# Attention in an alignment, attention and expert kernel: the exponentials are transposed three heads behind the scores instead of two

### What does this kernel compute?

```python
Q = (xr @ Wq).reshape(B, S, N_HEADS, D_K).transpose(0, 2, 1, 3)
Q = Q.reshape(B, N_GROUPS, HPG, S, D_K)
K = (xr @ Wk).reshape(B, S, N_GROUPS, D_K).transpose(0, 2, 1, 3)
V = (xr @ Wv).reshape(B, S, N_GROUPS, D_K).transpose(0, 2, 1, 3)
scores = jnp.einsum('bghsd,bgtd->bghst', Q, K) / jnp.sqrt(jnp.float32(D_K))
mask = jnp.triu(jnp.full((S, S), -1000000000.0, dtype=scores.dtype), k=1)
attn = jax.nn.softmax(scores + mask, axis=-1)
out = jnp.einsum('bghst,bgtd->bghsd', attn, V)
```

### Which lines change?

The transposes move from two to three steps behind the scores, the copies out of PSUM from three to four, and the value products of four heads from the steps h = 3, 7, 11, 15 to h = 0, 4, 8, 12. ScalarE still copies at odd steps and VectorE at even ones; each now has the heads of the other parity. No buffer and no other step moves.

```diff
@@ ScalarE
-                    if g % 2 == 1 and 3 <= g < B * NH + 3:
-                        evac(g - 3)
+                    if g % 2 == 1 and 4 <= g < B * NH + 4:
+                        evac(g - 4)
@@ TensorE
-                    if 2 <= g < B * NH + 2:
-                        turn(g - 2)
-                    if g % HPG == HPG - 1 and 2 * HPG <= g + 1 <= B * NH + HPG:
-                        pv(g // HPG - 1)
+                    if 3 <= g < B * NH + 3:
+                        turn(g - 3)
+                    if g % HPG == 0 and 2 * HPG <= g <= B * NH + HPG:
+                        pv(g // HPG - 2)
@@ VectorE
-                    if g % 2 == 0 and 3 <= g < B * NH + 3:
-                        evac(g - 3)
+                    if g % 2 == 0 and 4 <= g < B * NH + 4:
+                        evac(g - 4)
```

### Where does the old version spend its time?

One profiled execution on the slowest core, in us unless ns is written; L12 is line 12 of the kernel. 1 busy time (PEld: TensorE's weight loads), 2 busy tenths in 40 slices (PEclk: granted clock), 3 DMA queues, 4 the chain that ended last, 5 costly groups with the idle time before them and its releaser, 6 DMA issues. The chain is left out here.

```text
span 947.2 us, 16072 instructions
## 1 busy us (share of the span) xinstructions
PE 642.6 (68%) x5046; PEld 578.1 (61%) x5046; DVE 535.4 (57%) x1767; ACT 341.4 (36%) x1113; POOL 334.5 (35%) x390
## 2 busy tenths in 40 slices
PE   0710000052788888887875299799999799999994
PEld 0510000031576667666764299799999799999994
DVE  4328887983767676767765235445544444444542
ACT  1310000001466776767764133233333233333331
POOL 4000000006823143333032428846747822325431
PEclk9965555575779999989999599899999899999998
DMA  8153110003710010010011366969397951221221
GB/s 230 42 88 63 29 30 15 14 0 133 222 46 13 12 37 22 12 46 12 12 46 46 108 181 188 289 138 283 76 259 211 275 120 22 35 32 30 67 31 17
DMA packets 84235, 83.68 MB, mean 88 GB/s; under 512 B 43368, under 2 KB 72272, under 8 KB 84048
## 3 DMA queue, kind: packets, MB, share of 16 engines
q0 software_dynamic: 26880, 60.11, 22.8%
q1 hardware_dynamic: 52432, 21.26, 9.8%
q10 hardware_dynamic: 4864, 1.60, 0.7%
HBM read 64.51 MB, written 18.38 MB: 88 GB/s over the span
## 5 line engine op out<-in xcount | busy, mean ns | idle before, releaser
L1054 PE MATMUL bank<-KZ,wsplit 128*128 128x256 f32 x1920 | 255.3, 287 | 15.3 <-POOL wsplit L578 13.8
L1054 PEld LDWEIGHTS bank<-KZ,wsplit 128*128 128x128 f32 x1920 | 242.7, 194 | 17.2 <-issue 17.2
L1428 DVE SCALAR_TENSOR_TENSOR bank<-bank,b2T,X 128x256 f32<-128x256 f32 x160 | 78.9, 493 | 190.1 <-ACT X L826 190.1
L826 ACT ACTIVATE X<-bank,b1T 128x256 f32<-128x256 f32 x160 | 75.8, 474 | 254.7 <-PE bank L1054 252.8
L1069 PE MATMUL bank<-wsplit,QT 128*128 128x256 f32 x960 | 140.8, 286 | 8.2 <-DVE QT L1413 6.0
L1069 PEld LDWEIGHTS bank<-wsplit,QT 128*128 128x128 f32 x960 | 123.5, 188 | 16.9 <-DVE QT L1413 10.1
L993 PE MATMUL bank<-ident,attention 128*128 128x128 f32 x384 | 69.7, 293 | 38.2 <-ACT attention L789 19.8
L867 PE MATMUL bank<-CE,rowin 8*120 8x15 f32 x2 | 0.6, 366 | 136.6 <-DVE align L1164 136.6
L558 POOL DMA_DIRECT2D raw<-in_W x24 | 19.7, 820 | 202.6 <-DVE r L1212 196.4
L982 PE MATMUL bank<-KZ,QT 128*128 128x128 f32 (+1 forms) x256 | 82.6, 347 | 4.7 <-ACT KZ L748 4.7
L867 PEld LDWEIGHTS bank<-CE,rowin 8*120 8x120 f32 x2 | 0.5, 293 | 137.0 <-DVE align L1164 137.0
(11 more groups left out here) (228 smaller groups left out, 1162.3 us busy)
## 6 DMA issues: line engine op xcount, KB each, us to landing
raw<-in_W POOLq DMA_DIRECT2D x24, 1024.0 KB, 6.6
wsplit<-in_W POOLq DMA_DIRECT2D x24, 1024.0 KB, 9.3
X<-expert_rows SPq DMA_DIRECT2D x21, 256.0 KB, 2.7
expert_rows<-padrow SPq DMA_DIRECT2D x8, 260.0 KB, 2.5
X<-in_x SPq DMA_DIRECT2D x8, 256.0 KB, 4.9
dist_skewed<-align SPq DMA_DIRECT2D x4, 512.0 KB
align<-dist_skewed SPq DMA_DIRECT2D x4, 512.0 KB, 6.8
out<-X SPq DMA_DIRECT2D x8, 256.0 KB, 2.1
```

The costliest lines, as they stand in the source:

```text
L826: act.activation(silu[:, f % 2, :], HB[f % 3][:, 0, :], ACT.Silu, bias=b1T[:, e, f:f + 1]).then_inc(s_silu, 1)
L1054: last = pe.matmul(HB[f % 3][:, j, :], w[:, c, o], x[:, c, :], start=(c == 0 and k == 0), stop=(c == 1 and k == 2))
L1428: dve.scalar_tensor_tensor(HB[f % 3][:, 0, :], HB[f % 3][:, 1, :], b2T[:, e, f:f + 1], silu[:, f % 2, :], ALU.add, ALU.mult).then_inc(s_hb, 1)
```

### What were the times without the change?

| | us |
|---|---|
| median of 3 runs | 947.19 |
| the profiled execution: time | 948.97 |
| its span | 947.2 |
| from 290 to 500 us of the span (attention in steady state), 210 us: PE busy | 171.85 |
| the same: DVE busy | 148.94 |
| the same: ACT busy | 147.76 |

### What did the forecast say?

The prediction took TensorE as busiest but not full, idle ahead of the transposes. It summed 947.2 + 1.7 (value products) + 1.3 (late values copy) to about 950 us, no change, range 943.5 to 956 us.

### Faster or slower?

Slower: a run takes 0.75% more time than it did.

The changed kernel took 955.94 us, the median of 10 runs (951.71 to 960.83), beside 948.68 us before (10 runs, 943.9 to 953.03): a ratio of 1.0075, 95% interval 1.0042 to 1.0108. It is slower by about 7 us. The two profiled executions differ by less, 951.0 us of span after 947.2; the one after was granted a slightly higher clock on average (0.867 of full speed beside 0.864).

The account below looks back on a forecast made before the run.

Parts of the forecast that it names:

- The copy that frees a PSUM bank, not the exponentials, ends the transposes' waits: Transposes, 270 to 490 us: waits end with the PSUM copy, which keeps its place; almost none of 29.5 us comes back.
- Value products moved from h = 15 to h = 0: Sequence start: products no longer fill the 0.83 us key wait but cover 0.62 us; 0.24 us in 7 sequences, 1.7 us.
- The last value products of a sequence move behind the projection at h = 3: From h = 3 to h = 4: ScalarE's copy of next values waits, estimated 0.9 us later, at most 5.4 us in 6 sequences.
- Most of that goes into slack: After the late values copy: ScalarE and VectorE slack absorbs most of at most 5.4 us; about 1.3 us reaches TensorE.
- The way to a slower kernel: Late values copy holds back exponentials and Q split in full: 5.4 us, with 1.7 us gives 954 us; slower: chance 0.35.

### Why the prediction named the cause and missed its size

The prediction was 950 us, no change; the kernel took 955.94 us beside 948.68, slower by a clear 0.75% and at the upper edge of the stated range. Of the 5.9 us between the two, 1.5 us lie in the starting point, 947.2 us of three runs in place of 948.68 us of ten. Step by step (h counts the 16 steps of a sequence):

- *The copy that frees a PSUM bank, not the exponentials, ends the transposes' waits, so a third head between them brings nothing.* Right as to the third head: with the value products alone moved and the transposes still two heads behind, the kernel took 957.14 us, as slow as the changed one. Wrong in that almost none of the 29.5 us of those waits would come back: 9.7 us of them went (to 19.8 us). But the kernel without the third head showed 19.2 us, so it is the place of the value products that shortens these waits, and other waits of TensorE grew by as much or more.
- *Value products moved from h = 15 to h = 0 cost about 0.24 us in each sequence.* At full clock the first three steps of a sequence took 3.48 us before and 3.66 us after, 0.18 us more. A part was missing: behind the doubled wait for the keys (about 1.65 us in place of 0.83) TensorE's granted clock fell to half speed in some sequences, and the same steps then took 5.20 us or more, as the last section tells. It is not the main cause: the kernel with three of four value products moved had the same wait and the same falls in its trace, and was not slower (ratio 0.9955).
- *The last value products of a sequence move behind the projection at h = 3, and ScalarE's copy of the next values has to wait for them, an estimated 0.9 us more in 6 sequences, at most 5.4 us.* Right in kind, half in size: counted from the scores of h = 3, the copy began 3.31 us after them before and 5.11 us after them now, 1.80 us later. ScalarE's waits ahead of it grew by 5.6 us in all (7.2 to 12.8), close to the 5.4 us, but that is luck: one of the six waits before was 2.8 us long, in a stretch partly at half speed, and the others 0.88 us each, against 2.14 us in every one of the six now.
- *Most of that goes into slack, about 1.3 us reaches TensorE.* This is the step that failed most. There was no slack in that stretch. The late copy held the copies of Q and K behind it in ScalarE's list, those held VectorE's split of Q (9.0 us of waits in place of none), and VectorE's next entry, the spread row sums, came late for TensorE's transposes, all in a row of engines that each work their list in order. From h = 3 to 6 a sequence took 8.56 us in place of 6.77, 1.79 us more, as much as the copy came late. With a third buffer for the values in the changed kernel it took 7.26 us, 1.30 us less; six times that is 7.8 us, and the kernel as a whole went from 955.94 to 947.8 us, 8.1 us by the medians (5.8 us between runs of like clock). So it is not a quarter of the delay that arrives but most of it, about 1.3 of 1.8 us; the other 0.5 us are the left-out term at the end of this list.
- *The way to a slower kernel*, the delay of the copy reaching TensorE in full, 5.4 us, and 954 us in all, was named, and is what happened. That its figure comes within 2 us is partly luck, as it was added up from half the delay, from 1.7 us for the first steps, and from a starting point that was 1.5 us low.
- A term was left out: at h = 3 the value products also covered TensorE's wait for the transposed rows of x. It now stands about 0.9 us there in each sequence (5.2 us in six), and of the 1.79 us that the stretch from h = 3 to 6 lost, 0.49 us stay with three buffers. In the other direction the steps from h = 6 on took 21.13 us a sequence in place of 21.64, which the sum did not have either; as the kernel before with a third buffer took 21.24 us there with the same work, the gain is between 0.1 and 0.5 us.

The main cause, then: the last value products of a sequence and the copy that overwrites their operand two sequences later share two buffers, and the change put the products behind the point where the copy wants to begin. With a third buffer the loss is gone (947.8 us, ratio 1.0017 to the kernel before, 0.9988 to 1.0046), while the same third buffer in the kernel before changed nothing (1.0006). What the runs leave open is the small rest: the value products alone with three buffers took 952.5 us (ratio 1.0052), the changed kernel with three 947.8 us, and the two intervals overlap; whether the third head brings a little there was not settled.

The Trainium skill says, under Perfetto Trace Analysis, Optimization Strategy, that the same gap repeating through a stretch on the engine that should be saturated can mean that there are too few buffers. The trace agrees as to the buffers: with one more of them the six waits of 2.14 us, one in each of six sequences, fell to 0.53 us, in which the copy waits for its own input alone. But these gaps stood on ScalarE, busy for 36% of the span, and not on TensorE, the busiest engine here.

### What carries over to other kernels?

When a consumer moves one step later in a software pipeline, look not only at what it waits for but at who waits for it to be done: every buffer that it reads comes free later, and a writer on another engine may sit just ahead of it. A wait that arises in the middle of an in-order list is paid by all that follows in that list, so price it by what the next engines need from that list, and assume slack only where a row shows it. Work that fills another engine's wait is free where it stands; moving it uncovers one wait and covers another, and the two nearly cancelled here: in the changed kernel with three value buffers the transposes waited 7.1 us less than before (29.5 to 22.4), the first scores and the first projection together 7.8 us more.

### What did the runs show of the hardware?

TensorE's granted clock differs from run to run of the same kernel, and the time goes with it. Of the 46 runs of the kernel before that ran beside the experiments, the 14 with a mean granted clock of 0.866 to 0.868 had a median of 946.3 us, the 13 with 0.860 to 0.862 one of 950.2 us. In a stretch the two levels are plain; the windows view of the changed kernel, the first three steps of two sequences with the same work (stretch, its length, busy us and instructions of PE, PEld, DVE, ACT, POOL, granted clock, DMA share, GB/s):

```profile
380.50:384.20 3.70, 3.68 (x42) 3.16 (x42) 1.89 (x7) 2.99 (x13) 0.00 (x0) 1.00 0.00 0
310.95:316.15 5.20, 5.20 (x42) 4.14 (x42) 2.24 (x7) 3.27 (x14) 0.00 (x0) 0.67 0.00 0
```

The same steps took about 1.5 us longer where about two thirds of the stretch ran at half speed, 1.2 GHz in place of 2.4 (an estimate from the mean of 0.67). Ahead of both TensorE had stood for the keys, 1.66 us and 1.64 us, and in both it was busy without a pause. Such falls go with the change: of the sequences whose first three steps have no routing beside them, four in each profiled execution, 10 of 20 had one in the five kernels with value products moved, and none of 8 in the two with the products at their old place, where the wait was 0.83 us and TensorE was busy for 2.86 of 3.48 us. Whether the longer wait or the denser work behind it brings the fall was not tried, and each kernel has one trace.

So kernels that differ by half a per cent are best compared at like clocks too, though this takes out what a change itself does to the clock. At 0.866 to 0.868 the changed kernel had 952.7 us (5 runs), with three value buffers 946.95 us (4 runs), the value products alone with three buffers 948.3 us (4 runs), beside the 946.3 us of before: the order of the medians holds, and the rest that stayed with the third buffer shrinks to 0.7 and 2.0 us. At 0.860 to 0.862 the kernel with three of four value products moved had 950.4 us (2 runs) beside 950.2 us before. But 8 of its 12 runs were granted 0.871 to 0.874 and had a median of 940.9 us, and of the 46 runs of the kernel before only one came so high (942.5 us at 0.875). An estimate from the two groups of the kernel before, 0.65 us for each 0.001, puts it at about 943 us at 0.872. So the larger part of the ratio of 0.9955 goes with the clock, about 2 us stay open, and why that kernel was granted more was not tried.
